# Tail keys of an attention product: high and low parts stacked in one contraction

### What does this kernel compute?

```python
# xn = layernorm(x)
queries = xn @ Wq.T + bq
keys    = ctx_1024 @ Wk.T + bk
values  = ctx_1024 @ Wv.T + bv
attn    = softmax(queries @ keys.T / 16)            # 2048 x 1601
x = x + tanh(g_xattn) * ((xn + attn @ values) @ Wo.T + bo)
z = layernorm(x)
x = x + tanh(g_ffn) * top2_of_8_experts(z)          # per expert: gelu(z @ W1.T) @ W2.T, rank 64
```

### Which lines change?

The weighing of the 65-row tile takes two matmuls for each half in place of three. 63 (`STACKED`) of its rows of `pT_hi` are copied under the 65 rows of `pT_lo`, which makes a contraction of 128 rows, and the other 2 (`OVER`) under the 65 rows of `pT_hi`, a contraction of 67. VO is laid out once to fit: the rows of `VO_lo` that these meet stand beside them, and the first 65 rows of `VO_lo` become those of `VO_hi`. The copies are transfers from SBUF to SBUF on SyncE's queue: three for VO, and two for each of the 8 groups. SyncE waits for `pT_hi` before each pair, and `weigh(g, 0)` waits for the pair.

```diff
+    STACKED = P - REST
+    OVER = REST - STACKED
...
@@ SyncE, after the loads of the weights and ahead of the stores of the output
+            sp.wait_ge(s_vo_lo, KT)
+            sp.wait_ge(s_ones, 3)
+            sp.dma_start(f32(VO_hi[REST:REST + OVER, FULL, :]), f32(VO_lo[STACKED:REST, FULL, :])
+                         ).then_inc(s_voHi, 16)
+            sp.dma_start(f32(VO_lo[REST:P, FULL, :]), f32(VO_lo[0:STACKED, FULL, :])).then_inc(s_voLo, 16)
+            sp.wait_ge(s_voHi, 16)
+            sp.wait_ge(s_voLo, 16)
+            sp.dma_start(f32(VO_lo[0:REST, FULL, :]), f32(VO_hi[0:REST, FULL, :])).then_inc(s_voCopy, 16)
+
+            for g in range(GROUPS):
+                sp.wait_ge(s_pT_hi, NP * g + 1)
+                if g >= 1:
+                    sp.wait_ge(s_weighed, NP * (g - 1) + 1)
+                sp.dma_start(f32(pT_lo[REST:P, FULL, :]), f32(pT_hi[0:STACKED, FULL, :])).then_inc(s_stack, 16)
+                sp.dma_start(f32(pT_hi[REST:REST + OVER, FULL, :]), f32(pT_hi[STACKED:REST, FULL, :])
+                             ).then_inc(s_stack, 16)
...
@@ TensorE, weigh(g, i), in the branch for i == 0
+                    pe.wait_ge(s_stack, 32 * (g + 1))
+                    if g == 0:
+                        pe.wait_ge(s_voCopy, 16)
+                    for h in range(2):
+                        cols = slice(h * P, (h + 1) * P)
+                        rows = REST + OVER
+                        pe.matmul(A[h][:, 0:DV], pT_hi[0:rows, FULL, cols], VO_hi[0:rows, FULL, :],
+                                  start=True, stop=False)
+                        mm = pe.matmul(A[h][:, 0:DV], pT_lo[:, FULL, cols], VO_lo[:, FULL, :], start=False,
+                                       stop=False)
+                    mm.then_inc(s_weighed, 1)
+                    return
...
-                                   VO_hi[0:k, n, :], VO_lo[0:k, n, :], i == 0, n == FULL - 1)
+                                   VO_hi[0:k, n, :], VO_lo[0:k, n, :], False, n == FULL - 1)
```

More of the change, by code:

```diff
@@ L209, in flamingo_layer @@
         s_mB = sem("query_max_spread"); s_shift = sem("scores_less_max"); s_exp = sem("probs_ready")
-        s_pT_hi = sem("pT_hi_ready"); s_pT_lo = sem("pT_lo_ready"); s_weighed = sem("attention_product")
+        s_pT_hi = sem("pT_hi_ready"); s_stack = sem("tail_probs_stacked");
+        s_voHi = sem("VO_hi_tail_stacked"); s_voLo = sem("VO_lo_tail_stacked"); s_voCopy = sem("VO_tail_copied");
+        s_pT_lo = sem("pT_lo_ready"); s_weighed = sem("attention_product")
         s_inv = sem("row_inv_ready"); s_gain = sem("row_gain_ready")
```

### What did one profiled run look like?

The page is one execution under the profiler, slowest core; times in us unless marked ns, Lnnn a source line. Parts: engine busy times, 40 slices in busy tenths (PEclk is TensorE's granted clock), DMA queues, the critical chain, the costliest instruction groups (busy, mean ns, idle before and its releaser), DMA issues.

```text
span 272.5 us, 5772 instructions
## 1 busy us (share of the span) xinstructions
PE 262.9 (96%) x2112; PEld 257.4 (94%) x2112; DVE 201.9 (74%) x503; ACT 164.9 (61%) x380; POOL 112.8 (41%) x146
## 2 busy tenths in 40 slices
PE   6999989989999999999999999999989999999995
PEld 6898989988999999999999999999979999999994
DVE  0699687888877788688688677777677397777784
ACT  2555744997584775776667665666485354555540
POOL 2013420465266177167257345337577153222221
PEclk9999999999999999999999999999999999999999
DMA  6930500000000000000000000000000001111112
GB/s 184 384 140 9 146 4 0 2 0 1 2 0 2 0 2 2 2 0 2 0 2 0 0 2 1 2 0 2 1 0 2 0 2 38 43 38 41 38 40 81
DMA packets 7228, 8.32 MB, mean 31 GB/s; under 512 B 3670, under 2 KB 5536, under 8 KB 6944
## 3 DMA queue, kind: packets, MB, share of 16 engines
q1 hardware_dynamic: 6656, 7.95, 8.6%
q10 hardware_dynamic: 544, 0.00, 0.1%
HBM read 5.85 MB, written 2.10 MB: 29 GB/s over the span
## 4 chain that ended last, share of the span: by engine, by line
PE 86%; DVE 6%; ACT 4%; DMA 2%; issue 1%; SPq 0%; ACTq 0%
PE S L469 13%; PE S L471 12%; PE S L470 12%; PE A L469 11%; PE A L471 11%; PE A L470 11%; DVE max_parts L1211 4%; DMA ctx_nat<-in_ctx 2%; ACT sT_odd L933 1%; PE S L483 1%; PE T L706 1%; PE B L737 1%; PE A L737 1%; DVE max_part L1219 1%; PE T L469 1%
## 5 line engine op out<-in xcount | busy, mean ns | idle before, releaser
L469 PE MATMUL A<-VO_hi,pT_hi 128*128 128x258 f32 (+1 forms) x208 | 60.2, 289 | 0.5 <-DVE X L1256 0.5
L469 PE MATMUL S<-xnT_hi,KQ_hi 128*128 128x256 f32 (+1 forms) x208 | 59.3, 285 | 0.5 <-DVE w1T_lo L1271 0.5
L471 PE MATMUL A<-VO_hi,pT_lo 128*128 128x258 f32 (+1 forms) x208 | 58.8, 282 | 0.0
L470 PE MATMUL A<-VO_lo,pT_hi 128*128 128x258 f32 (+1 forms) x208 | 58.7, 282 | 0.0
L471 PE MATMUL S<-xnT_hi,KQ_lo 128*128 128x256 f32 (+1 forms) x208 | 58.5, 281 | 0.0
L470 PE MATMUL S<-xnT_lo,KQ_hi 128*128 128x256 f32 (+1 forms) x208 | 58.3, 280 | 0.0
L411 POOL TENSOR_TENSOR pT_lo<-ctx_nat,pT_hi 128x512 fp32r<-128x512 f32 (+1 forms) x28 | 33.8, 1215 | 47.2 <-ACT pT_hi L947 47.2
L411 POOL TENSOR_TENSOR pT_lo<-sT_odd,pT_hi 128x512 fp32r<-128x512 f32 (+1 forms) x28 | 33.9, 1215 | 37.5 <-ACT pT_hi L947 37.5
L469 PEld LDWEIGHTS A<-VO_hi,pT_hi 128*128 128x128 f32 (+1 forms) x208 | 39.2, 189 | 0.7 <-issue 0.7
L470 PEld LDWEIGHTS A<-VO_lo,pT_hi 128*128 128x128 f32 (+1 forms) x208 | 39.5, 190 | 0.0
L469 PEld LDWEIGHTS S<-xnT_hi,KQ_hi 128*128 128x128 f32 (+1 forms) x208 | 38.3, 184 | 1.2 <-DVE w1T_lo L1271 0.7
(11 more groups left out here) (207 smaller groups left out, 658.5 us busy)
## 6 DMA issues: line engine op xcount, KB each, us to landing
X<-in_x SPq DMA_DIRECT2D x2, 1024.0 KB, 8.3
out<-X SPq DMA_DIRECT2D x7, 256.0 KB, 2.0
ctx_nat<-in_ctx SPq DMA_DIRECT2D x2, 512.0 KB, 5.8
ctx_nat<-in_ctx SPq DMA_DIRECT2D x2, 256.0 KB, 3.8
w_kv<-in_L_ffn_W SPq DMA_DIRECT2D x1, 512.0 KB, 3.8
w_out<-in_L_ffn_W SPq DMA_DIRECT2D x2, 256.0 KB, 4.3
w_kv<-in_L_xattn_Wk SPq DMA_DIRECT2D x1, 256.0 KB, 4.7
wq<-in_L_xattn_Wq SPq DMA_DIRECT2D x1, 256.0 KB, 5.0
```

The source lines that it names most:

```text
L469: pe.matmul(dst, lhs_hi, rhs_hi, start=first, stop=False)
L470: pe.matmul(dst, lhs_hi, rhs_lo, start=False, stop=False)
L471: return pe.matmul(dst, lhs_lo, rhs_hi, start=False, stop=last)
```

### How fast was the old version?

| | before |
|---|---|
| median of 3 runs | 273.07 us (272.9 to 273.97) |
| profiled execution, its own time | 274.29 us |
| span of its profile | 272.5 us |
| TensorE matmul (PE) busy | 262.9 us (96%), 2112 records |
| VectorE (DVE) busy | 201.9 us (74%) |
| ScalarE (ACT) busy | 164.9 us (61%) |
| GpSimd (POOL) busy | 112.8 us (41%) |
| DMA | 8.32 MB, mean 31 GB/s |
| granted TensorE clock | 1.00 over the span, 2.4 GHz |
| chain that ended last | PE 86%, DVE 6%, ACT 4%, DMA 2% |

### Did it help?

Change in run time: -0.58%.

| | before | changed |
|---|---|---|
| median of 20 runs | 273.26 us (272.85 to 274.29) | 272.07 us (271.32 to 272.89) |
| ratio | | 0.9942, 95% interval 0.9931 to 0.9954 |
| profiled execution, its own time | 274.29 us | 272.73 us |
| span of its profile | 272.5 us | 270.9 us |
| PE busy | 262.9 us, 2112 records | 260.2 us, 2096 records |

The changed kernel is faster by 0.58% (0.46 to 0.69%) by the ratio on record, about 1.6 us. The two medians lie only 1.19 us apart, and the reason is in the single times. Both kernels have two clusters of them with a gap between: 12 times from 272.85 to 273.55 us and 8 from 273.97 to 274.29 before, 10 from 271.32 to 271.89 and 10 from 272.26 to 272.89 changed.

What follows compares the result with a forecast made beforehand. The prediction took TensorE to bound the kernel where the change acts: 273.07 us, less 1.9 us for sixteen matmuls, plus 0.1 us around the last scores, gives 271.2 us, range 270.3 to 272.6.

Steps and rivals of the forecast that it cites:

- Direction and range: Whole kernel: 271.2 us, range 270.3 to 272.6; faster by over 0.5% with chance 0.68.
- The price of a matmul: Weighing of the 65-row tile: 0.12 us per matmul, also contracting over 67 or 128 rows; 16 fewer save 1.9 us.
- The transfers: SyncE's copies for VO and each group: off the path, 4.7 us allowed for each, landing before the weighing that needs them.
- What was lost around TensorE's waits: Around the last scores: VectorE's chains start at a TensorE product and move forward with it; perhaps 0.1 us lost.
- The rival reading: Rival set for the experiments: all eight groups save, but transfers or larger contractions take 0.3 to 0.4 us back; no chance given.

### Why was the prediction right, and which term of it was off?

The queries go in 8 groups, and each had six matmuls for the 65-row tile before and has four now.

**Direction and range: right.** 271.2 us with 270.3 to 272.6 was forecast, and the median is 272.07 us. TensorE bounds the kernel, and matmuls taken off it shorten the time: a kernel that only leaves out the sixteen matmuls, without any transfer, has a ratio of 0.9943 to the kernel before, and the full change 0.9942. The sixteen matmuls that TensorE no longer does are the main cause of the gain of 0.58%; in the traces, past the first 15 us, the gain is 1.52 us.

**The price of a matmul: right.** The prediction took the distance of two starts, 0.12 us, and not the 0.28 us of a matmul's record, and said that a contraction over 67 or 128 rows costs no more than one over 65. Four matmuls now take 0.49 us where six took 0.72. Had the records' 0.28 us been added up, the sum would have been 4.5 us, three times the gain.

**The transfers: right, in time and nearly free.** For three transfers in a row 14.1 us were allowed; a transfer inside SBUF of 63 KB took at most 2.4 us, and the last for group 0 is issued 11 us ahead of its use. With all transfers but the old three matmuls the kernel kept its time, ratio 1.0002 (0.9986 to 1.0019); its trace is 0.20 us longer. The trace of the full change is 0.11 us longer than that of the kernel that only leaves the matmuls out. So nearly free means 0.1 to 0.2 us here, by single traces.

**What was lost around TensorE's waits: mis-sized, 0.1 us forecast, some 0.4 us measured.** The prediction said that no other engine holds TensorE back while groups 0 to 5 are weighed, and that around the last scores the chains of VectorE start at a TensorE product and so move forward with it. The first is false for group 0: right behind its weighing TensorE waits for VectorE to make `w1T_lo`, 0.54 us before and 0.78 us after the change, and its next matmul starts at 67.44 and 67.41. The wait of 0.54 us stood in the trace of the kernel before, ready to be read. The second overlooks that the weighing of group 6, whose following transpose waits for VectorE's `max_col`, is not on such a chain but beside it: from VectorE's first step to the transpose of `max_col` it is 1.92 us with six matmuls and with four. Two of eight groups therefore gave nothing, 2 x 0.24 = 0.48 us, and the other six gave 1.56 us, which is the measured 1.52 within 0.05. When `w1T_lo` was made earlier and the transpose of `max_col` put one piece of the weighing later, in the kernel before and in the changed one alike, the traces of the two differed by 1.85 us, with a gain in each of the eight groups. The rival reading, that the transfers or the larger contractions took the difference, is ruled out for most of it by the kernel without either, which gained 1.63 us in its trace and lost the same two groups; 0.11 us is the most that is left for that reading. It is the traces that show this, one of each kernel: the intervals of the times allow both.

**The rest of the distance.** 272.07 lies 0.9 us above the forecast, and the mis-sized term explains 0.3 of it (0.4 measured where 0.1 was taken off). The other 0.6 us lie in where the medians fall. The forecast starts from 273.07 us, the median of the first 3 of the 20 runs of the kernel before, which lies in the lower of its two clusters (272.85 to 273.55 us); the median of the changed kernel falls in the gap between its clusters, and the median of its lower one is 271.47 us, 0.3 above the forecast. What makes two clusters was not tested, and 19 later runs of the kernel before (median 273.75 us) do not show the same gap; the varying first 15 us of the execution, 13.71 to 15.21 us in the six profiles, are of the right size.

### What carries over to other kernels?

Cutting work on the bounding engine saves the distance between two starts, times the number of instructions, but only where that work, and not another engine's, is what holds the next instruction back. For a saving repeated in each round, go through the rounds one by one and look at the first wait behind each place: where another engine's result ends it and the chain to that result does not pass through the work that is cut, that round gives nothing. Such a wait is often cheap to remove: making `w1T_lo` in time in which VectorE was idle took 0.75 us off this kernel's trace without the change, half of what the whole change brought.

### What did the runs show of the hardware?

One more wait seems to cost time where an engine stands at it, even when its condition should long have been met. In group 6 TensorE waits for VectorE to add the output of the group before to `X`. With the wait for the transfers, issued 13 us ahead, behind that one, TensorE started 0.25 to 0.26 us after the end of `X` in all three kernels that have it, and 0.14 us in the three without it (190.89 to 191.03 before, 189.55 to 189.69 with the sixteen matmuls left out, 188.65 to 188.79 before with moved orders). The three kernels with the wait also have the transfers themselves, and no run has one without the other, so the wait as the cause is an inference. Whether a wait that is met early costs less ahead of the one that will be late was not tried.

The first 15 us of an execution vary by about as much as this change moves. The transposes of Wo began at 15.14 us before, 15.10 changed, 14.98 with the transfers alone, 15.21 with the matmuls alone, and with moved orders at 13.71 without and 14.67 with the change, with the same instructions ahead of them. The first products of the weights, four and four matmuls, took this long in the kernel before and in the one before with moved orders:

```profile
7.19 2.08 PE L499 MATMUL T<-wq,w_kv 128*128 128x257 f32 x4
9.06 1.71 PE L499 MATMUL A<-wq,w_kv 128*128 128x257 f32 x4
```

```profile
6.92 1.14 PE L499 MATMUL T<-wq,w_kv 128*128 128x257 f32 x4 [0.41 <-DMA wq<-in_L_xattn_Wq]
7.90 1.03 PE L499 MATMUL A<-wq,w_kv 128*128 128x257 f32 x4
```

The second kernel took 0.55 and 0.60 of the first one's time, near the half that the higher of TensorE's two clock levels, 1.2 and 2.4 GHz, would give beside the lower, yet the record of the granted clock shows 1.00 for both from 6 to 10 us; in the changed kernel's profile it shows 0.50 from 8 to 10 us, with 1.92 us for the second four. So the record did not show each slow stretch here, and that these were stretches at the lower level is an inference from the durations. The Trainium skill's page "TensorE: Matmul & The Clock Gate", section "Seeing it yourself", warns that the clock's events in a trace have been seen to be unreliable; if the inference holds, these rows bear it out.
